# Heads, keys and expert weights in another order, and a router with masked maxima, in a two-layer block

## The diff under test

- In the first attention, from step 1 on, TensorE transposes the next step's head ("p2") before it projects chunks ("p1"). ScalarE copies that head out before its exponentials instead of behind them, and at unit 0 of a step the chunks' copies as well.
- The keys of the second attention, in step 16 before, are built in step 15. The first two gate and up pairs run in step 16, and the logits of batches 0 and 1 run in steps 15 and 16; those of batches 2 and 3 follow in the experts' part. They share one bank.
- The layer norm of a finished batch stands one unit later, and the last rounding one unit earlier. The expert weights are loaded and split one step earlier. The gate's matrix has its own transfer and semaphore, and its space no longer overlaps that of the attention.
- In the router, multiply and reduce over 8 chunks with 4x4x32 products become: an additive mask over experts outside the first four, a maximum over 32 experts, and a minimum of ranks for the position. The sum over eight one-hot rows is three additions in halves.
- The last two products that absorb the second attention's key weights stand between the first weighings.

The diff, cut to its core:

```diff
@@ -117,11 +117,13 @@
             do("p2", s, P2ORDER[4])
         if s == 0 and k < 2:
             do("p2", 0, P2ORDER[3 + k])
+        if s and s + 1 < STEPS and k:
+            do("p2", s + 1, P2ORDER[k - 1])
         if s + 2 < STEPS and k < 3:
             for c in (2 * ((s + 2) % 4), 2 * ((s + 2) % 4) + 1):
                 do("p1", (s + 2) // 4, c, PARTS[k])
-        if s + 1 < STEPS and k:
-            do("p2", s + 1, P2ORDER[k - 1])
+        if s == 0 and k:
+            do("p2", 1, P2ORDER[k - 1])
         if (s, k) == (0, 1):
             do("ln", 3)
         if s % 4 == 2 and gp < 3 and k == 2:
@@ -136,37 +138,52 @@
         if s and k == 3:
             do("project", s - 1, 0)
             do("project", s - 1, 1)
-        if s == STEPS and k == 1:
+        if s == 15 and k == 1:
             do("keys")
+        if s == 15 and k == 2:
+            do("keys_r")
+        if s == 15 and k == 3:
+            do("logits", 0)
+        if s == STEPS and k == 2:
+            do("early", 0, 0)
+        if s == STEPS and k == 3:
+            do("early", 1, 0)
+            do("logits", 1)
         if s == STEPS and k == 4:
             do("project", s - 1, 2)
             do("project", s - 1, 3)
-        if s > 13 and k == 4:
-            do("xs", s - 14)
+        if s > 14 and k == 0:
+            do("xs", s - 15)
+        if s == STEPS and k == 4:
+            do("xs", 2)
...
 MOE = [(j, h) for j in range(21) for h in range(2)] + [(j, h) for h in range(2) for j in range(21, 24)]
-EARLY = [(0, 1), (1, 1)] + [(j, h) for j in range(2, NPRE) for h in range(2)]
+FIRST = [(0, 0), (1, 0)]
+EARLY = [(2, 0), (0, 1), (1, 1), (2, 1)] + [(j, h) for j in range(3, NPRE) for h in range(2)]
 FFN = [(j, h) for h in range(2) for j in range(6)]
 
 
 def moe_order(do):
 
-    do("early", 0, 0)
-    do("early", 1, 0)
-    do("xs", 3)
-    do("logits")
     for n, (j, h) in enumerate(EARLY):
         do("early", j, h)
+        if n == 0:
+            do("xs", 3)
+            do("logits", 2)
+            do("logits", 3)
         if n == 3:
-            do("absorb")
-        if n == 1:
             do("turn_oh")
-        if n == 2:
+            do("absorb", 0)
+            do("absorb", 1)
             do("rows")
         if n == 10:
             do("turn_cw")
-    for n in range(len(MOE) + 2):
+    do("weigh", *MOE[0])
+    do("weigh", *MOE[1])
+    do("absorb", 2)
+    do("absorb", 3)
+    for n in range(2, len(MOE) + 2):
...
+        B.fill("lg", 0)
+        B.ring([(gu, j, h) for j, h in FIRST for gu in ("g", "u")], (1, 3, 4))
+        B.ring(fills(moe_order, {"early": lambda j, h: [("g", j, h), ("u", j, h)]}), (3, 4, 1, 2))
         B.ring(fills(moe_order, {
-            "early": lambda j, h: [("g", j, h), ("u", j, h)],
             "weigh": lambda j, h: ([("g", j, h), ("u", j, h)] if j >= NPRE else []) + [("c", j, h)],
             "outmix": lambda: [("bp", z) for z in range(4)], "keymix": lambda: [("km", z) for z in range(8)]}), (0, 1, 2, 3))
         B.ring(fills(moe_order, {
-            "xs": lambda bb: [("xs", bb)], "logits": lambda: ["lg"], "absorb": lambda: [("aw", z) for z in range(4)],
+            "xs": lambda bb: [("xs", bb)], "absorb": lambda z: [("aw", z)] if z < 2 else [],
             "turn_oh": lambda: [("oh", 0), ("oh", 1)], "rows": lambda: [("rr", 0), ("rr", 1)],
-            "turn_cw": lambda: ["cw"]}), (4, 5, 6, 7))
+            "turn_cw": lambda: ["cw"]}), (5, 6, 7))
+        B.ring([("aw", 2), ("aw", 3)], (7, 6))
...
-            def logits():
+            def logits(bb):
                 b = fill("lg")
-                for bb in range(4):
-                    emptied(("xs", bb))
+                emptied(("xs", bb))
                 w.wait_ge(gate_hi, 1)
                 w.wait_ge(gate_lo, 1)
-                for c in range(8):
+                for c in (2 * bb, 2 * bb + 1):
                     n = 0
                     for k in range(2):
                         for a, g_ in ((xq[0], gh), (xq[0], gl), (xq[1], gh)):
                             t = e.matmul(PS[:, b, c * 32:(c + 1) * 32], a[:, k, c * 128:(c + 1) * 128], g_[:, k, :],
                                          start=(n == 0), stop=(n == 5))
                             n += 1
+                if bb == 3:
+                    t.then_inc(full[b], 1)
...
+            def early(j, h):
+                n = pairs.index((j, h))
+                b = w.filled(("g", j, h))
+                e.activation(pre[2 * j + h], PS[:, b, :], ACT.Silu).then_inc(free[b], 1)
+                b = w.filled(("u", j, h))
+                if n > 3:
+                    w.wait_ge(multiplied_e.sem, multiplied_e.at[pairs[n - 2]])
+                copy(up_of(n), PS[:, b, :]).then_inc(free[b], 1)
...
+                if 0 < s < STEPS and k == 0:
+                    take_p2(s, P2ORDER[4])
+                if s == 0 and k < 2:
+                    take_p2(0, P2ORDER[3 + k])
+                if s and s + 1 < STEPS and k:
+                    take_p2(s + 1, P2ORDER[k - 1])
+                rows = (2 * ((s + 2) % 4), 2 * ((s + 2) % 4) + 1) if s + 2 < STEPS and k < 3 else ()
+                if s and k == 0:
+                    for c in rows:
+                        take_p1((s + 2) // 4, c, PARTS[k])
                 if n < len(units):
                     exps(s, k)
-                if s == STEPS and k == 1:
+                if s == 15 and k == 1:
                     take_keys()
+                if s == 15 and k == 2:
+                    take_kr()
+                if s == 15 and k == 4:
+                    place_keys()
+                if s == 14 and k == 0:
+                    w.wait_ge(gate_in, 16)
+                    copy(flat(gh), gst[:]).then_inc(gate_hi, 1)
+                if s == STEPS and k in (2, 3):
+                    w.filled(("p2", STEPS - 1, P2ORDER[-1]))
+                    early(*FIRST[k - 2])
                 if (s, k) == (0, 0):
                     div(10)
                     div(11)
@@ -1172,15 +1230,11 @@
                 if (s, k) == (1, 0):
                     div(14)
                     div(15)
-                if 0 < s < STEPS and k == 0:
-                    take_p2(s, P2ORDER[4])
-                if s == 0 and k < 2:
-                    take_p2(0, P2ORDER[3 + k])
-                if s + 2 < STEPS and k < 3:
-                    for c in (2 * ((s + 2) % 4), 2 * ((s + 2) % 4) + 1):
+                if s == 0 or k:
+                    for c in rows:
                         take_p1((s + 2) // 4, c, PARTS[k])
-                if s + 1 < STEPS and k:
-                    take_p2(s + 1, P2ORDER[k - 1])
+                if s == 0 and k:
+                    take_p2(1, P2ORDER[k - 1])
...
-                if s and k in (2, 4):
-                    other.append(lambda: round_y(s - 1, k // 2 - 1))
+                if s and k in (2, 3 if s == STEPS else 4):
+                    other.append(lambda: round_y(s - 1, int(k > 2)))
                 weave(chain(*one), chain(*other))
+                if s == 14 and k == 1:
+                    w.wait_ge(gate_hi, 1)
+                    e.tensor_tensor(flat(gl), gst[:], flat(gh).bitcast(F32), ALU.subtract).then_inc(gate_lo, 1)
                 if s == STEPS and k == 4:
                     add_o(s - 1)
-                if s > 13 and k == 2:
+                if s > 13 and k == 3:
                     ln_m(s - 14)
-                if s > 13 and k == 4:
-                    split_x(s - 14)
-            ln_m(3)
-
-            dv = Steps(sem("vector_experts"))
+                if s > 14 and k == 0:
+                    split_x(s - 15)
             w.emptied(("o", STEPS - 1))
             e.memset(bd[:], 0.0).then_inc(sim_zero, 1)
+            ln_m(3)
+            split_x(2)
             split_x(3)
-            w.wait_ge(gate_hi, 1)
-            e.tensor_tensor(flat(gl), gst[:], flat(gh).bitcast(F32), ALU.subtract).then_inc(gate_lo, 1)
-            w.wait_ge(sim_in, 64)
-            w.wait_ge(id_in, 16)
-            e.scalar_tensor_tensor(tmp[0][:, 0:128], idf[:, :], -1.0, bd[:], ALU.mult, ALU.mult).then_inc(dv.sem, 1)
-            w.wait_ge(dv.sem, dv.up())
-            e.tensor_tensor(bd[:], bd[:], tmp[0][:, 0:128], ALU.add).then_inc(dv.sem, 1)
-            w.wait_ge(dv.sem, dv.up())
-            e.tensor_tensor(bd[:], bd[:], idf[:, :], ALU.add).then_inc(sim_ready, 1)
+
+            dv = Steps(sem("vector_experts"))
...
-            e.tensor_tensor(OH[:], up(i8f[:], 32), iota.unsqueeze(1).to_broadcast([128, 64, 32]), ALU.is_equal).then_inc(onehot, 1)
+            w.wait_ge(router_in, 48)
+            OH4 = OH[:].rearrange("p (c r) e -> p c r e", r=8)
+            i84 = i8f[:].rearrange("p (c r) -> p c r", r=8)
+            for r, signal in ((4, onehot), (0, dv.sem)):
+                e.tensor_tensor(OH4[:, :, r:r + 4, :], i84[:, :, r:r + 4].unsqueeze(3).to_broadcast([128, 8, 4, 32]),
+                                iota.unsqueeze(1).unsqueeze(1).to_broadcast([128, 8, 4, 32]), ALU.is_equal).then_inc(signal, 1)
```

(127 more changed lines are left out.)

30 lines of the change are left out of this document (11 added, 19 removed).

## What the kernel has to compute

```python
# first attention: batch 4, 256 positions, width 256, 16 query heads, 8 key groups, head size 128
q = ln(fp8_linear(ln_out, wq));  k = ln(fp8_linear(ln_out, wk));  v = fp8_linear(ln_out, wv)
core = gqa(q, k, v)
xout = gqa(ln(fp8_linear(ln_out, wqx)), kx, vx)       # 64 context positions
catq = div_clamp_fp8(concatenate([core, xout]), proj_smooth)
x = x + einsum('bsi,oi->bso', catq, wproj) * scale

# mixture of experts on layernorm(x): 32 experts, width 96, top 8
router_probs = softmax(x @ gate_weight.T)
top_value, indices = top_k(router_probs, 8)
weights = top_value / clip(sum(top_value), 1e-12)
prim, sec = indices[:, :4], indices[:, 4:]
sim_cand = sim[sec[:, :, None], prim[:, None, :]]     # the diagonal of sim is 1
best_sim, best_i = max(sim_cand, -1), argmax(sim_cand, -1)
new_sec = where(best_sim < 0.5, sec, prim[best_i])
combine = sum(one_hot(concatenate([prim, new_sec])) * weights[..., None], axis=1)
for each expert: y = y + (silu(x @ wg.T) * (x @ wu.T)) @ wd.T * combine[:, expert]
```

## The kernel as it stood

| what | value |
| --- | --- |
| median of 3 runs (lowest to highest) | 958.69 us (955.24 to 959.07) |
| the profiled execution: its own time, and its span | 958.78 us, 957.0 us |
| TensorE busy in the span | 841.0 us (88%) |
| VectorE, ScalarE, GpSimd busy | 679.8 us, 509.1 us, 434.8 us |
| TensorE busy, 80 to 430 us (seven stretches of 50 us) | 41.19 + 46.78 + 43.79 + 45.06 + 46.49 + 43.67 + 46.76 = 313.7 us |
| TensorE busy, 480:510, 510:540, 540:560, 560:580, 580:600 us | 19.22, 21.09, 17.19, 20.00, 15.96 us |
| granted TensorE clock in those five | 1.00, 0.77, 0.66, 1.00, 0.91 |
| TensorE's idle time before the matmul at 531.53 us | 6.62 us, ended by VectorE's `cat` |

### One profiled run, no edit

The page is one execution under the profiler, slowest core; times in us unless marked ns, Lnnn a source line. Parts: engine busy times, 40 slices in busy tenths (PEclk is TensorE's granted clock), DMA queues, the critical chain, the costliest instruction groups (busy, mean ns, idle before and its releaser), DMA issues.

```text
span 957.0 us, 14527 instructions
## 1 busy us (share of the span) xinstructions
PE 841.0 (88%) x4936; PEld 706.9 (74%) x4936; DVE 679.8 (71%) x1631; ACT 509.1 (53%) x1185; POOL 434.8 (45%) x796
## 2 busy tenths in 40 slices
PE   3668898998989889998667698899999999999998
PEld 2456777877878778887556686788888878777787
DVE  7678977779876788778788568655554476877543
ACT  5567676676577765677453354333333243546432
POOL 5757757686565875654635146321120004870000
PEclk9789999999999999999998789999999999999999
DMA  6000110011101020001010311051100010100001
GB/s 212 13 0 1 45 56 1 1 34 56 45 1 34 23 77 1 2 1 50 20 50 17 105 35 34 28 198 50 51 17 1 1 39 1 45 23 1 1 1 45
DMA packets 24746, 33.92 MB, mean 35 GB/s; under 512 B 3328, under 2 KB 17472, under 8 KB 24544
## 3 DMA queue, kind: packets, MB, share of 16 engines
q1 hardware_dynamic: 23168, 29.22, 9.9%
q10 hardware_dynamic: 1504, 3.77, 1.1%
HBM read 31.93 MB, written 1.05 MB: 34 GB/s over the span
## 4 chain that ended last, share of the span: by engine, by line
PE 51%; DVE 27%; ACT 15%; issue 5%; POOL 1%; DMA 0%; ACTq 0%; DVEq 0%
PE PS L719 17%; PE PS L793 8%; ACT P L1040 3%; DVE cat L1428 3%; ACT raw L1012 3%; PE PS L894 3%; DVE st L1520 3%; DVE yb L1424 2%; DVE sm L1584 2%; PE PS L611 2%; PE PS L674 2%; PE PS L849 2%; PE PS L632 2%; DVE fb L1420 2%; PE PS L583 2%
## 5 line engine op out<-in xcount | busy, mean ns | idle before, releaser
L2052 POOL TENSOR_SCALAR raw<-raw,mvq,rsq 128x128 f32<-128x128 f32 x320 | 178.6, 572 | 1.7
L719 PE MATMUL PS<-xq,WH 128*128 128x512 f32 x480 | 152.6, 399 | 0.0
L583 PE MATMUL PS<-WH,xq 128*128 128x256 f32 (+1 forms) x256 | 93.5, 380 | 30.2 <-DVE xq L1428 16.7
L1040 ACT ACTIVATE P<-PS,sm 128x256 f32<-128x256 f32 x128 | 60.6, 490 | 86.8 <-DVE sm L1584 86.8
L719 PEld LDWEIGHTS PS<-xq,WH 128*128 128x128 f32 x480 | 88.2, 191 | 16.7 <-issue 0.5
L719 PE MATMUL PS<-xq,WL 128*128 128x512 f32 x240 | 94.4, 393 | 0.0
L674 PE MATMUL PS<-PH,cat 128*128 128x256 f32 x256 | 67.8, 301 | 24.1 <-DVE cat L1428 19.9
L583 PE MATMUL PS<-WL,xq 128*128 128x256 f32 (+1 forms) x256 | 87.9, 358 | 0.0
L583 PEld LDWEIGHTS PS<-WH,xq 128*128 128x128 f32 x256 | 52.7, 206 | 42.2 <-ACT vr L1012 14.2
L793 PE MATMUL PS<-xq,m_hh 128*128 128x256 f32 x384 | 76.8, 299 | 3.2 <-DVE m_hl L1851 3.2
L1520 DVE BATCH_NORM_STATS2 st<-raw 128x6 f32<-128x128 f32 x320 | 74.4, 278 | 4.2 <-ACT raw L1012 3.5
(11 more groups left out here) (278 smaller groups left out, 2242.7 us busy)
## 6 DMA issues: line engine op xcount, KB each, us to landing
wst<-in_wgu SPq DMA_DIRECT2D x24, 256.0 KB, 3.0
wst<-in_wall SPq DMA_DIRECT2D x18, 256.0 KB, 3.1
dst<-in_wdn SPq DMA_DIRECT2D x24, 128.0 KB, 2.0
wst<-in_wkvx SPq DMA_DIRECT2D x8, 256.0 KB, 3.0
m_pre<-in_wo ACTq DMA_DIRECT2D x1, 2048.0 KB, 8.0
wst<-in_fgu SPq DMA_DIRECT2D x6, 256.0 KB, 2.7
P<-in_wall SPq DMA_DIRECT2D x5, 256.0 KB, 7.5
l_KZ<-in_wproj SPq DMA_DIRECT2D x4, 256.0 KB, 3.8
```

What stands on the lines that cost most here:

```text
L583: t = e.matmul(PS[:, b, o:o + n], xq[s][:, k, c * 128:(c + 1) * 128], W[:, k, w0:w0 + n], start=(k == 0 and i == 0), stop=(k == 1 and i == 1))
L719: t = e.matmul(PS[:, b, :], W[wi][:, gu, k, :], a[:, k, cols], start=(n == 0), stop=(n == 5))
L1040: t = e.activation(P_[:, c, :], PS[:, b, c * 256:(c + 1) * 256], ACT.Exp, bias=m[:, 0, c:c + 1], accum_out=m[:, 1, c:c + 1])
L2052: t = e.tensor_scalar(v, v, mvq[:, par, n, 0:1], rsq[:, par, n:n + 1], ALU.add, ALU.mult)
```

## A guess before measuring

It bounded the first attention by TensorE's 36 us of idle time, as the fullest engine there. Terms 6 + 4 + 4 + 2 + 6 = 22 us off 958.7 gave 937 us, range 923 to 951 us.

## Measured

The kernel now needs 3.2% less time.

| kernel | median (lowest to highest) | ratio to before, 95% interval |
| --- | --- | --- |
| before | 958.88 us (955.24 to 959.56) | |
| after | 928.43 us (924.01 to 929.91) | 0.9682, 0.9641 to 0.9724 |

The kernel is 30.5 us faster. The profiled execution of after has a span of 922.1 us, 34.9 less than the one of before. It was the fastest of the four, so differences of the two traces add up to 34.9, not to 30.5. The kernel before has four runs here, one more than the three in the table of before.

The account below looks back on a forecast made before the run.

Parts of the forecast that it names:

- 6 us for the order of the units: First attention: copying heads ahead of the exponentials and transposing them before projecting recovers part of TensorE's idle time, 6 us.
- 16 for the rest: End of the attention and router: 4 us earlier end, 4 us idle, 2 us start, 6 us work moved into holes.
- The bound in the prediction, 36 us of idle time: First attention, 80 to 430 us: TensorE's idle time, the most that a new order can give.
- the end of the attention, 4 us: Third layer norm moves behind the rounding that the last projection waits for, so the attention ends about 4 us earlier.
- 6 us for work moved into holes: TensorE's work that moves into its holes, worth some 6 us more.
- the logits are ready some 9 us earlier: Before the router: earlier attention end and half the logits in TensorE's holes make the logits ready some 9 us earlier.
- The step for the router, 8 us less on its chain: Router's chain on VectorE: fewer passes replace multiply and reduce and the one-hot reduction, about 8 us less.
- The forecast of the masked candidates: Router on VectorE: passes of some 6.5 us replace multiply and reduce over eight chunks, 12.2 us.
- The ranks, forecast at 2 us: Router: the ranks cost about 2 us, largely inside the wait for the gathered rows.
- The three additions, forecast at 2.3 us: Router on VectorE: passes of some 2.3 us replace the reduction of the one-hot products, 3.9 us.
- the 4.0 us idle goes, and 2 us of the start behind it: TensorE at 592.2 us: weights come before they are wanted, removing 4.0 us idle and some 2 us of the start.
- The slower case, 966 us: First attention: earlier transposes delay exponentials 0.15 us in each of 80 units, end's gain lost to lower clock; slower: 0.04.

## Review

### Why the prediction was right, and where it missed

The main cause of the measured outcome is the new order of the units in the first attention, on TensorE and ScalarE together. With that alone in the kernel before, the time went from 958.1 to 933.6 us, 24.5 of the 30.5 us. All the rest together (end of the attention, keys, early products, logits by batch, router) gave 6.2 us when it was put in alone (951.9 us). The total was forecast as 937 us, with a range of 923 to 951 us, and 928.4 us was measured. The forecast splits into 6 us for the order of the units and 16 for the rest, and both were far off, in opposite directions.

**The step that failed most: 6 us for the order of the units.** It measured 24.5 us. The change lets TensorE transpose the next head before it projects chunks, and ScalarE copy it out before its exponentials. The mechanism was named rightly: TensorE waits until ScalarE has copied a transposed head out of its bank, and the copy can stand in ScalarE's wait for VectorE's maximum. The size came from no row: the prediction reasoned that the chain alternates between three engines, "so only part comes back", and took 6 us. This is the chain of waits of the kernel before over the first units of one step (start us, us, what; ScalarE is ACT, TensorE is PE):

```profile
150.36 1.02 ACT P L1040 x4
151.38 0.67 ACT qxT L1029
152.05 0.36 ACT raw L1012
...
154.36 0.91 ACT P L1040 x4
...
155.66 0.77 ACT raw L1012
156.42 0.68 ACT kT L1029
...
157.24 0.63 PE PS L632 x4
```

From 150.36 to 157.10 us ScalarE does one thing after another, after it had stood idle for 4.9 us, waiting for VectorE's maxima. The copy of the head (`kT`) comes last in its unit, and TensorE waits for the bank that it empties to transpose the next probabilities. The same step in the kernel with the new order alone:

```profile
147.52 0.86 PE PS L613 x4
148.38 0.44 PE PS L604 x4
148.82 1.84 PE PS L585 x8
150.66 1.06 PE PS L661 x8
151.72 0.59 PE PS L634 x4
152.31 0.88 PE PS L613 x4
```

TensorE follows itself here; ScalarE is off the chain. From 80 to 430 us TensorE's waits for the copies of heads were 13.8 + 5.7 = 19.5 us before and 0.5 us then, and its busy time in those 350 us rose from 313.7 to 331.5 us, by 17.7 us. The bound in the prediction, 36 us of idle time in that stretch, held, and half of it came back, not a sixth.

**How the gain splits is settled only in part.** TensorE's half alone made the kernel 5.0 us slower (963.2 us), ScalarE's half alone 12.1 us faster (946.0 us); the remaining 17.4 us need both. With both halves, but with ScalarE's copies of the projected chunks left behind the exponentials, the kernel took 936.3 us, 21.3 us less than its own runs of before (957.65 us). So the heads' copies, with TensorE's order, carry most of the gain, and putting the chunks' copies of unit 0 in front as well gave the last 3 to 5 us. Two reasons are left for the heads' part: their banks come free earlier, or ScalarE's work fills a wait. To tell them apart, a spare copy of 0.63 us was put into each of 71 units of the kernel with the new order (933.6 us), with the banks released early in both runs. It cost 4.1 us ahead of the exponentials and 8.9 us behind them by the medians, 6.5 and 9.6 us by the ratios to their own runs of before. So in that kernel the place of such a copy is worth 3 to 5 us at most. That the rest is the earlier release of the banks fits TensorE's vanished waits, but no run took the release away alone, so it is argued and not shown.

**The step for the end of the attention, 4 us: not found.** With the whole new end but the old order of units, the last output projection started at 535.2 us, against 534.7 before; in the two main traces the end of the attention gained 1.5 us more than its middle (26.6 against 25.1 us). The layer norm did leave the chain, but early products and half of the logits now stand on TensorE between the projections. The 6 us for work moved into holes and these 4 us look like one gain, counted twice: from the last output projection to the logits the traces show 19.7 us before (534.7 to 554.4) and 13.1 us after (508.1 to 521.2), 6.6 us less.

**The step "the logits are ready some 9 us earlier": 6.2 us.** With the new end alone they came at 548.2 us, against 554.4, and the kernel's median fell by the same 6.2 us. The logits that moved between other products got cheap: in the kernel after, 24 of their 48 matmuls took 1.25 + 1.24 us at a granted clock of 1.00 (2.4 GHz). The other 24 still took 4.93 us at 0.50 (1.2 GHz), behind 3.5 us in which TensorE stood idle for the last layer norm. Before, all 48 took 10.01 us, at a mean granted clock of 0.52.

**The step for the router, 8 us less on its chain: 2.7 us.** The chain took 41.7 us before and 39.0 after; with the old arithmetic in the new place it took 42.3 us, and the kernel 929.7 us. The forecast of the masked candidates was right for the new steps, 6.4 us for 6.5, and short on what they replace: 15.2 us went, the multiply and reduce of 12.2 and a search among the candidates of 2.9. That part gained 8.8 us, not 5.7. Other parts gave most of it back. Splitting the comparison that makes the one-hot rows in two took 4.5 us where one step took 2.3, and the forecast had no term for it. The ranks, forecast at 2 us inside the wait for the gathered rows, took 5.5 us. So from the comparison to the gathered rows' first use it took 11.2 us (526.53 to 537.77) where it had taken 7.8 (559.45 to 567.29). The three additions, forecast at 2.3 us for a reduction of 3.91, took 5.3. A step of 128x256 elements had taken 0.42 us in the kernel before, and each of the three steps that gather the ranks took 1.38 us, beside a busy GpSimd. The terms of that forecast (12.2 + 3.9 - 6.5 - 2.3) also give 7.3 us and not 8.

**The step "the 4.0 us idle goes, and 2 us of the start behind it": wrong.** The wait for the router's weights is 5.6 us where it was 4.0. The logits came 33.2 us earlier and the weights 35.9 us, but TensorE had also reached the point where it wants them 37.5 us earlier (554.71 against 592.20 us): 33.2 us with the logits and 4.3 us more. Between the logits and that point TensorE has one expert product less (12 matmuls of 128x512, 2.7 us), which now stands ahead of the logits. Half of the products that absorb the second attention's keys (1.1 us) now stand behind the wait. When the consumer and the producer are both sped up, the wait between them is the difference of two gains, and here the consumer gained more. From the weights to the first product of the weighed experts it took 7.9 us before and 8.8 after, so nothing came of the 2 us.

**The slower case, 966 us, did not occur, and its terms do not give its number.** 0.15 us in each of 80 units is 12 us, which gives 970.7 us, or 964.7 if the 6 us for the order stand.

By the terms: 6 forecast and 24.5 measured for the order, 16 forecast and 6.2 measured for the rest. That 22 forecast and 30.5 measured lie as near as they do is luck: the sum of two errors.

### What to carry to other kernels

On an engine that works in order, look at what stands behind a wait and does not need what is waited for. Work that empties a bank for another engine belongs in front, and the engine that fills the bank has to deliver early as well: one side alone gave 12 us faster or 5 us slower, both 24.5.

Size such a change by the chain of one period of the loop, and by the waits that it removes summed over all periods (here 19.5 us from 80 to 430 us, nearer to the 24.5 measured for the whole kernel than the 6 that were guessed). When both the maker and the user of a value are moved, forecast the two arrival times, not the wait.

### What the runs showed of the hardware

In these traces short steps of VectorE took three to four times as long while GpSimd worked. In order of time, all engines but those two left out, of the kernel after:

```profile
555.39 1.71 POOL L2118 TENSOR_TENSOR WL<-wst,WH 128x512 fp32r<-128x512 f32 x1
556.01 1.37 DVE L1882 TENSOR_TENSOR m_cw<-l_KM 128x256 f32<-128x256 f32 x1
557.06 1.44 POOL L2175 TENSOR_TENSOR m_pre<-m_pre,m_sg 128x512 f32<-128x512 f32 x1
557.41 1.23 DVE L1886 CAST m_c<-m_cw 128x256 bf16<-128x256 f32 x1
558.68 0.43 DVE L1888 TENSOR_TENSOR m_cw<-m_cw,m_c 128x256 f32<-128x256 f32 x1
559.14 0.29 DVE L1886 CAST m_c<-m_cw 128x256 bf16<-128x256 f32 x1
```

The same cast took 1.23 us while GpSimd's multiplication ran until 558.50 us, and 0.29 us behind it. A tensor_tensor of 128x256 took 1.37 us beside GpSimd, and another of that size, which reads other tiles, 0.43 us alone. GpSimd's own step on 128x512 went from 1.3 to 2.3 us in such a stretch (529.92 us). The three rank steps took 1.38 us each, from 532.4 to 536.5 us, where GpSimd hardly paused. One step can be compared with itself in two kernels: the last step of the router's mask in the kernel after, where GpSimd had stopped at 536.29 us, and in the kernel after without the new order, where GpSimd ran from 562.21 to 563.67 us.

```profile
536.61 0.29 DVE L1831 TENSOR_SCALAR m_ng<-m_rk 128x256 f32<-128x256 f32 x1
```

```profile
562.57 1.26 DVE L1823 TENSOR_SCALAR m_ng<-m_rk 128x256 f32<-128x256 f32 x1
```

It took 0.29 us alone and 1.26 us beside GpSimd. No run took GpSimd's work away, so the link is read from the traces alone.

The Trainium skill, page "SBUF — State Buffer", section "Who interferes with whom", states that a VectorE instruction with two SBUF inputs contends with a GpSimd instruction that reads SBUF, and that for an instruction in a 2-port mode, which a cast or a `tensor_scalar` can enter, whichever engine issues first holds the pair of SBUF ports that the two share for the whole instruction while the other blocks. The traces agree with that, with 1.37 against 0.43 us, 1.23 against 0.29 us and 1.26 against 0.29 us; they do not show which mode a step ran in. The additions in halves have two SBUF inputs and the one reduction has one: the page says that `tensor_reduce` never contends on trn2. The reduction of 128x2048 took 3.91 us in the kernel before, with GpSimd busy throughout, and 3.61 us with the old arithmetic in the new place, with GpSimd busy for its first 1.1 us. That agrees but for 0.3 us.
